# Weights and the last block's store moved in fifteen short pieces: a sign convolution after group normalisation on eight cores

### What does this kernel compute?

```python
# x: (8, 32, 384, 384) f32, L0_conv_W: (32, 32, 3, 3) f32
def _gn(v, G=16, eps=1e-5):                # groups of two channels
    g = v.reshape(B_, G, C_ // G, H_, W_)
    m = jnp.mean(g, axis=(2, 3, 4), keepdims=True)
    s = jnp.var(g, axis=(2, 3, 4), keepdims=True)
    return ((g - m) / jnp.sqrt(s + eps)).reshape(v.shape)
# _L0_conv_ref: 3x3 convolution, stride 1, padding 1, of sign(input) with sign(W)
x = x + _L0_conv_ref(_gn(x), L0_conv_W)
```

### What was edited?

The one load of the weights becomes fifteen, over 2, 3, 4, and so on to 15 partitions, and 9. The last store, of one block, is cut over the partitions in the same way. Each piece has a semaphore of its own: VectorE waits for fifteen before it takes the weights' signs, and SyncE for fifteen at the end.

```diff
+SMALL_SPANS = (2, 3, 4, 5, 6, 7, 8, 9, 10, 11, 12, 13, 14, 15, 9)
...
-        weights_in = sem("weights_in")
+        weights_in = [sem(f"weights_in_{n}") for n in range(len(SMALL_SPANS))]
+        last_stored = [sem(f"last_stored_{n}") for n in range(len(SMALL_SPANS))]
...
-            sp.dma_start(raw_weights[:], weights).then_inc(weights_in, 16)
-            for first, end in stores:
+            for n, (low, high) in enumerate(spans(SMALL_SPANS)):
+                sp.dma_start(raw_weights[low:high], weights[low:high]).then_inc(weights_in[n], 16)
+            for first, end in stores[:-1]:
                 sp.wait_ge(added, next(g for g, (_, last) in enumerate(adds) if end <= last) + 1)
                 sp.dma_start(out[:, first * W:end * W], image[:, first * W:end * W]).then_inc(stored, 16)
-            sp.wait_ge(stored, 16 * len(STORES))
+            first, end = stores[-1]
+            sp.wait_ge(added, len(adds))
+            for n, (low, high) in enumerate(spans(SMALL_SPANS)):
+                sp.dma_start(out[low:high, first * W:end * W], image[low:high, first * W:end * W]).then_inc(last_stored[n], 16)
+            sp.wait_ge(stored, 16 * (len(STORES) - 1))
+            for n in range(len(SMALL_SPANS)):
+                sp.wait_ge(last_stored[n], 16)
...
-            dve.wait_ge(weights_in, 16)
+            for n in range(len(SMALL_SPANS)):
+                dve.wait_ge(weights_in[n], 16)
```

### What does the profiler show before the change?

One profiled execution on the slowest core, in us unless ns is written; L12 is line 12 of the kernel. 1 busy time (PEld: TensorE's weight loads), 2 busy tenths in 40 slices (PEclk: granted clock), 3 DMA queues, 4 the chain that ended last, 5 costly groups with the idle time before them and its releaser, 6 DMA issues.

```text
span 127.3 us, 1633 instructions; the slowest of 8 cores (125.2 to 127.3 us)
## 1 busy us (share of the span) xinstructions
PE 60.8 (48%) x622; PEld 37.2 (29%) x622; DVE 72.0 (57%) x97; ACT 61.8 (49%) x67; POOL 20.7 (16%) x51
## 2 busy tenths in 40 slices
PE   0001000000110000169789999999999999992000
PEld 0001000000110000145336556565666666661000
DVE  0031000009900009984659999999999999995000
ACT  4031000009700009964599999999999991000000
POOL 3000000000000000000038776633312321000000
PEclk9999999999999999999999999999999999999555
DMA  4999988979989969899203699999999999999971
GB/s 129 350 299 293 371 278 293 448 278 355 371 278 371 340 209 305 305 334 309 99 3 124 241 392 378 319 347 391 368 334 341 346 319 380 344 355 333 343 256 50
DMA packets 6343, 38.11 MB, mean 299 GB/s; under 512 B 704, under 2 KB 1600, under 8 KB 5440
## 3 DMA queue, kind: packets, MB, share of 16 engines
q1 hardware_dynamic: 6336, 38.01, 88.4%
HBM read 19.14 MB, written 18.87 MB: 299 GB/s over the span
## 4 chain that ended last, share of the span: by engine, by line
DVE 45%; DMA 36%; issue 3%; another core or an unknown queue 3%; ACT 2%; SPq 1%; DVEq 0%; PE 0%; POOL 0%
DMA matrix_and_image<-x_pieces 36%; DVE matrix_and_image L211 29%; DVE sums L178 10%; DVE win_b L201 6%; ACT win_b L237 2%; SPq L164 1%; DVEq L70 0%; PE psum L277 0%; POOL win_a L254 0%; ACT scaled_totals L227 0%; DVEq L197 0%
## 5 line engine op out<-in xcount | busy, mean ns | idle before, releaser
L303 PE MATMUL psum<-win_a,sign_weights 128*64 128x384 fp8e4 x288 | 49.0, 328 | 0.8 <-DVE win_b L201 0.5
L303 PE MATMUL psum<-win_b,sign_weights 128*64 128x384 fp8e4 x288 | 49.0, 328 | 0.0
L178 DVE TENSOR_REDUCE sums<-matrix_and_image 128x1 f32<-128x3072 f32 (+3 forms) x11 | 20.5, 1895 | 42.6 <-DMA matrix_and_image<-x_pieces 42.6
L211 DVE TENSOR_TENSOR matrix_and_image<-psum,matrix_and_image 128x768 f32<-128x768 f32 (+1 forms) x53 | 44.0, 864 | 0.0
L222 ACT ACTIVATE psum<-matrix_and_image 128x3072 f32<-128x3072 f32 (+3 forms) x11 | 17.3, 1571 | 42.3 <-DMA matrix_and_image<-x_pieces 41.9
L237 ACT ACTIVATE win_b<-matrix_and_image,minus_mean 128x1536 fp8e4<-128x1536 f32 (+2 forms) x29 | 37.4, 1346 | 0.0
L303 PEld LDWEIGHTS psum<-win_a,sign_weights 128*64 128x64 bf16 x288 | 29.5, 109 | 19.4 <-DVE win_b L201 6.3
L273 PE MATMUL psum<-sums,matrix_and_image 128*128 128x2 f32 x18 | 4.6, 323 | 53.0 <-DVE sums L178 53.0
L303 PEld LDWEIGHTS psum<-win_b,sign_weights 128*64 128x64 bf16 x288 | 29.5, 109 | 0.0
L255 POOL COPY win_a<-win_b 32x384 int32<-32x384 int32 (+3 forms) x29 | 13.6, 467 | 80.6 <-ACT win_b L237 79.9
L273 PEld LDWEIGHTS psum<-sums,matrix_and_image 128*128 128x128 f32 x18 | 4.4, 287 | 54.3 <-DVE sums L178 43.5
(11 more groups left out here) (13 smaller groups left out, 3.0 us busy)
## 6 DMA issues: line engine op xcount, KB each, us to landing
matrix_and_image<-x_pieces SPq DMA_DIRECT2D x2, 6144.0 KB, 36.6
out_rows<-matrix_and_image SPq DMA_DIRECT2D x18, 384.0 KB, 4.3
out_rows<-matrix_and_image SPq DMA_DIRECT2D x8, 768.0 KB, 6.6
out_rows<-matrix_and_image SPq DMA_DIRECT2D x3, 1536.0 KB, 9.6
matrix_and_image<-x_pieces SPq DMA_DIRECT2D x3, 768.0 KB, 54.5
matrix_and_image<-x_pieces SPq DMA_DIRECT2D x1, 1600.0 KB, 7.5
matrix_and_image<-x_pieces SPq DMA_DIRECT2D x1, 1536.0 KB, 50.4
out_rows<-matrix_and_image SPq DMA_DIRECT2D x4, 192.0 KB, 4.9
```

Of the source, the lines that this page charges most:

```text
L178: nc.vector.tensor_reduce(total, part, AX.X, ALU.add).then_inc(dve_summed, 1)
L211: nc.vector.tensor_tensor(in_blocks[:, first:end], psum[:, bank:bank + end - first, 0:W], in_blocks[:, first:end], ALU.add).then_inc(added, 1)
L303: done = nc.tensor.matmul(psum[tile * TILE:(tile + 1) * TILE, k % BANKS, 0:W], sign_weights[:, at:at + TILE], window[:, start:start + W], ...
```

### How fast was the old version?

| what | value |
|---|---|
| time, median of 3 runs (lowest, highest) | 129.39 us (128.82 to 130.16) |
| span of the profiled execution, slowest core | 127.3 us |
| spans of the eight cores | 125.2 to 127.3 us |
| VectorE, ScalarE, TensorE busy | 57%, 49%, 48% |
| moved by DMA, mean rate | 38.11 MB, 299 GB/s |

### What was predicted before the run?

The prediction took the kernel to be bound by its transfers almost throughout, with the change acting at two seams. It added 0.5 us at the start and 0 on the tail to 129.39, about 129.9 us, range 128.3 to 132.6.

### What happened to the run time?

The edit cost 1.4% of the run time.

The changed kernel takes 130.94 us, the median of four runs (130.19 to 131.67), where the kernel before took 129.53 us beside it: a ratio of 1.0135, 95% interval 1.0080 to 1.0191. The forecast was 129.9 us. Some executions of any kernel here fall in a slower state of the chip; the ratios and their intervals leave them out, the medians do not. The profiled execution spans 129.3 us on its slowest core, and 126.8 to 129.3 us over the eight.

A forecast was written before the change was run, and what follows sets the result against it.

The forecast's parts named there:

- Two terms: At the convolution's start, +0.5 us for the weights' late landing; at the kernel's end, 0 for the last store's issues.
- The step that failed at the tail: Kernel's end: fifteen issues, 5.0 us, and a 1.9 us landing end at 124.6 us, before 127.3, hidden behind the backlog: 0.
- The step at the start: Convolution's start: the weights' pieces land later than VectorE's free time allows, adding 0.5 us to the start.
- their room: At the weights' landing: VectorE's free 0.53 us before its copy at 64.58 us, which a later landing could use up.
- The reason for that delay: Weights' load: the fullest DMA engine gets 15 rows where it had 8, 0.4 to 0.8 us, plus fourteen unpriced completions.
- The strongest other way: Kernel's end: late engines spared by short pieces lose eight rows and more, about 1 us; weights within room, 128.4 us.

### Why was the prediction right, and where steps of it failed?

The direction and the range held: about 129.9 us was forecast, between 128.3 and 132.6 us and rather slower than faster, and 130.94 us came. Slower by over 1% had been given a chance of 0.37, less than the 0.45 for within 1%. The 0.5 us forecast is a third of the measured 1.4 us, and it was put at the wrong seam. Two terms missed in opposite directions, and that the sum still fell in a range 4.3 us wide is in part luck.

**The main cause: fifteen short stores stand one behind another at the end of the kernel.** With the last store's pieces alone the kernel took 131.67 us beside 129.51, ratio 1.0173 (1.0109 to 1.0237), about the whole loss. In the changed kernel it takes 11.2 us from the last add to the end, on the mean of eight cores. With only the last store whole again it took 9.2 us, and in the kernel before 10.2 us. What ends the tail differs between the cores:

- On the odd cores it is the row of issues. The last piece's issue is over 9.3 us after the last add (the whole store's 2.6 to 2.8 us), its last completion lands 1.1 to 1.2 us later, and the end follows, 10.9 us after the last add on all four, within 0.1 us.
- On the even cores, the slowest one of the profiled execution among them, it is the row of completions. The last issue is over 8.2 us after the last add and the last data packet ends at 8.9 to 9.3 us, but the completions of twelve pieces land one behind another, 0.19 us each, until 10.8 to 11.3 us.

With those pieces issued half by SyncE and half by ScalarE, on its own queue, the tail was 10.0 us in place of the 11.0 us of one queue, and the ratio 1.0062 in place of 1.0173, each against the kernel before on its own chip. With sixteen pieces that use all 16 DMA engines evenly, the last issue ended 10.0 us after the last add, the tail grew to 12.5 us and the ratio to 1.0310, so it is not that the pieces are uneven.

**The step that failed at the tail.** The prediction priced fifteen issues at 0.332 us each, 5.0 us, added the shortest landing of 1.9 us, and let both hide behind the backlog of earlier stores: 0 on the tail. The price was an issue's least in the kernel before. That kernel's trace held the way to doubt it: its longest issue took 1.56 us, and its last two took 2.53 us together. At the tail of the slowest core the first two pieces cost 1.0 to 1.1 us each and the other thirteen 0.36 us on average, 6.85 us in all. The landing was short too: with one wait at the end the release came 2.8 us behind the last issue on an even core. So issues and landing took 9.6 us there where the sum had 6.9. In the kernel before, 9.2 us went by on that core from the start of the last store's issue (117.7 us) to the last release (126.9 us), so the pieces passed what the backlog hid. The term of 0 measured 1.0 us against the kernel before, and 2.0 us against the kernel with only the last store whole.

**The step at the start** said that the weights would land late by more than their room and cost 0.5 us. The delay was real and larger: VectorE started on them 1.7 us later behind its last sum, and TensorE 0.7 us. So the room, read as 0.53 us, was about 1.0 us. Little of it reached the end, for the last add came only 0.1 us later behind the last sum, and with the weights' pieces alone the time was 129.92 us beside 129.51, ratio 1.0042 with an interval from 0.9998 to 1.0087. The prediction took a later start for a later end and didn't ask whether the next stage could catch up.

**The reason for that delay** was said to be seven more rows on the most loaded DMA engine, 0.4 to 0.8 us, with fourteen more completions that no row priced. One engine that takes a row of every piece fits what the runs show, but the term without a price is the one that counts. On the slowest core the last data packet of the weights ended at 63.66 us, but the last completions of the fifteen pieces landed one after another from 63.20 to 65.71 us, 0.18 us apart: fourteen more are 2.5 us. Other runs agree. One wait in place of fifteen left the gap between the last sum's start and VectorE's start on the weights at 1.96 us, fifteen waits for one whole load made it 1.19 us, and sixteen even pieces, with a completion of each on every DMA engine, made it 2.75 us. Why completions land 0.18 us apart stays open. The Trainium skill, "DMA: Bandwidth & Descriptors", section "Anatomy of one DMA — SWDGE (gpsimd) path", ascribes most of the fixed cost of a transfer issued by GpSimd to the confirmation of the last write, which comes before the semaphore moves. These transfers are SyncE's; their semaphores too moved after the data, by 2.05 us for the last piece of the weights.

**The strongest other way**, that the late DMA engines are those that short pieces spare, so that the tail loses 1 us, did not come. On the even cores the completions say why: the engine that ended last took part in every piece from five rows up, twelve completions where the whole store gives one.

**The first theory after the result** was that fifteen waits in a row cost 0.07 to 0.12 us each. Both runs made for it contradict it: with one wait in place of them the kernel stays at 130.97 us, and with the waits alone it takes 129.52 us beside 129.51.

Open: how much of the gain from a second queue is issuing time and how much its shorter rows of completions, the 0.6% that remain with it, and why one DMA engine ends later than the others on even cores.

### What carries over to other kernels?

Work at the very end of a kernel, after the last result, is priced by its place. Cutting a last transfer in N pieces puts N issues in a row there, and up to N completions in a row on the DMA engine that all pieces share; only what is left of the backlog hides them. Price such issues by the ones that stand in the tail of the trace, not by the shortest of the whole kernel, and the completions at 0.16 to 0.19 us each on the fullest engine. The issues can be shared by two queues where an engine is idle: the Trainium skill, "DMA: Bandwidth & Descriptors", section "Issuing engines are not separate DMA queues", says that this saves the issuing time and nothing else. Here the tail went from 11.0 to 10.0 us with it, which the runs do not split into issuing time and other things. A delay at the start of a stage is worth only what the stage's end moves.

### What did the runs show of the hardware?

- A piece of fewer than 16 rows posts as many completions as it has rows: 6560 packets in the changed kernel, and ScalarE's seven pieces of 3 to 15 rows (63 in all) are 126 packets on their own queue. The semaphore of a piece of two rows moves three times, once with the issue and twice as the rows land (37.29, 62.44 and 63.20 us on the slowest core).

```profile
q10 hardware_dynamic: 126, 0.10, 0.2%
```

- A wait that is already met took 0.05 us on VectorE (0.69 us for fourteen).
- Short transfers on one queue can leave the semaphore behind the data. The last completions of fifteen pieces landed 0.16 to 0.18 us apart (median of each core, weights) and 0.19 us apart (last store, even cores). The last one came 1.8 to 2.1 us after the weights' last data packet, with the DMA engines' share at 0.00 for about 2 us on the slowest core.
- Even and odd cores differ at a tail of many short stores: with sixteen even pieces the last issue ended 10.0 us after the last add on all, but the wait behind it was 2.6 to 3.3 us on cores 0, 2, 4 and 6 and 1.1 us on the others. With the fifteen uneven pieces and one wait it was 2.2 to 3.0 and 1.1 to 1.2 us.
